# Attention followed by a mixture of experts on one core: group loads moved away from the last turns, one block for three expert stages, six slots instead of four

### Which function is being tuned?

```python
def reference(x, ...):
    xn = layernorm(x)
    return x + attention(xn) + ffn(xn)

def attention(x, qkv_w, qkv_norm_w, proj_w, proj_norm_w, norm_w, s):
    h = rmsnorm(x, qkv_norm_w)
    q, k, v = split(h @ ternary(qkv_w).T)            # 16 heads of 32, chunks of 128 tokens
    for each chunk:                                  # S is carried from chunk to chunk
        scores = (q @ k.T) * mask                    # mask = exp(-s * (t - t')), causal
        o = 32**-0.5 * (scores @ v + (q * exp(-s * t)) @ S)
        S = exp(-s * 128) * S + (k * exp(-s * (128 - t))).T @ v
    return rmsnorm(rmsnorm(o, norm_w), proj_norm_w) @ ternary(proj_w).T

def ffn(x, w_gate, w_gate_up, w_down, w_sh_gate_up, w_sh_down):
    probs = softmax(x @ w_gate)                      # 8 experts
    top2, ids = top_k(probs, 2);  top2 /= sum(top2)
    routed = sum over the two experts e: top2[e] * (silu(x @ G[e]) * (x @ U[e])) @ D[e]      # inner size 256
    shared = (silu(x @ Gs) * (x @ Us)) @ Ds          # inner size 1024
    return routed + shared
```

### Which lines change?

- The load of group 1 is issued in setup, behind the transposes of `hT`. In the last step both `turn_y` are issued first and the loads of groups 2 and 3 behind them, each still behind its wait on `split`. In the last step VectorE makes two pieces of group 1's low part, not three, ahead of the second `y_low`.
- The three expert stages become functions for each engine and run one after the other in a single block. The PSUM tensors `yp` and `rp` are shared by the stages, a new `rat` goes with them, and PE gets waits of its own where a stage takes a bank over from the one before.
- `XG` and `XH` go from 4 to 6; the four new slots lie in parts of the second half of `raw`. The first four tiles are gathered and turned as before, in the first shared stage; later gathers wait for the last routed expert's `split`, and in the routed stage a transpose is issued five tiles ahead instead of three.

```diff
@@ setup, SyncE
                     sp.dma_start_transpose(hT[:, u], hs[:, u].rearrange("p a c -> p (a c)")).then_inc(hT_in[u], 16)
+                load_group(sp, {"raw": raw, "raw_in": raw_in, "sgu": sgu, "sdn": sdn}, 1)
@@ attention, SyncE, step
                 elif front:
-                    load_group(sp, k, 1)
                     sp.wait_ge(S["hl_ready"], 2 * NCH)
                     load_group(sp, k, 0)
...
                 for u in range(B):
                     turn_y(u, q, par)
-                    if not front:
-                        sp.wait_ge(split, PIECES * (u + 1))
-                        load_group(sp, k, u + 2)
+                if not front:
+                    for g in range(2, GROUPS):
+                        sp.wait_ge(split, PIECES * (g - 1))
+                        load_group(sp, k, g)
@@ attention, VectorE, last_step
                 y_low(0, q, par)
-                low_group(1, range(0, 3))
+                low_group(1, range(0, 2))
                 y_low(1, q, par)
-                low_group(1, range(3, PIECES))
+                low_group(1, range(2, PIECES))
@@ experts
-        XG = 4
-        xg = raw[:, 0, 0:XG].bitcast(F16)
+        XG = 6
+        xg = [raw[:, b, i].bitcast(F16) for b, i in ((0, 0), (0, 1), (0, 2), (0, 3), (1, 2), (1, 3))]
...
-        XH = 4
-        xh = [raw[:, b, i].bitcast(F16).rearrange("p (k t) -> p k t", t=P) for b, i in ((0, XG), (0, XG + 1))]
+        XH = 6
+        xh = [raw[:, b, i].bitcast(F16).rearrange("p (k t) -> p k t", t=P) for b, i in ((0, 4), (0, 5))]
         xh += [k["xh_more"][:, i] for i in range(2)]
+        xh += [raw[:, 1, i].bitcast(F16).rearrange("p (k t) -> p k t", t=P) for i in (4, 5)]
+        EARLY = 4
...
+        yp = [c.enter_context(nc.psum_tensor(f"yp{i}", [P, DIM], F32)) for i in range(2)]
+        rp = c.enter_context(nc.psum_tensor("rp", [P, 2, TT * EXPERTS], F32))
+        rat = c.enter_context(nc.psum_tensor("rat", [P, FT, P], F32))
@@ shared, SyncE, end of the first half
-                                for r in range(XH):
-                                    turn(sp, r, S["sp_passed"])
+                            for r in range(EARLY):
+                                turn(sp, r)
@@ shared, TensorE, before the down matmuls
                                 if g == 0 and not first:
                                     pe.wait_ge(S["y_read"], B * (n - 1) + u + 1)
+                                elif g == 0 and half == 1:
+                                    pe.wait_ge(rows_read, SLOT_TILES)
@@ shared, GpSimd
                         pool.wait_ge(split, PIECES * (GROUPS + EXPERTS - 1))
                         pool.wait_ge(slot_in, 16)
-                        for r in range(2 * XG):
+                    for r in range(EARLY + XG):
+                        if r == EARLY:
+                            pool.wait_ge(split, PIECES * (GROUPS + EXPERTS))
                         if r >= XG:
                             pool.wait_ge(turned[r - XG], 16)
                         gather(pool, r)
@@ routed
-                at = [c.enter_context(nc.psum_tensor(f"rat{i}", [P, FT, P], F32)) for i in range(2)]
-                yp = [c.enter_context(nc.psum_tensor(f"ryp{i}", [P, DIM], F32)) for i in range(2)]
+            at = [rp[:, 0].rearrange("p (f t) -> p f t", f=FT), rat[:]]
@@ routed, SyncE
+                turn(sp, EARLY)
                 for r in range(SLOT_TILES):
-                        if XH <= r + 3 < SLOT_TILES:
-                            wait_apart(sp, S["gu_full"], r + 3 - XH + 1, S["sp_passed"])
-                            turn(sp, r + 3, S["sp_passed"])
+                    if r + XH - 1 < SLOT_TILES:
+                        wait_apart(sp, S["gu_full"], max(r, 1), passed)
+                        turn(sp, r + XH - 1)
                     store(r)
@@ routed, GpSimd
-                    for r in range(2 * XG, SLOT_TILES):
+                for r in range(EARLY + XG, SLOT_TILES):
                         pool.wait_ge(turned[r % XH], 16 * ((r - XG) // XH + 1))
                         gather(pool, r)
@@ routed, TensorE, tile
                         if r > 1:
                             pe.wait_ge(S["y_ready"], r - 1)
+                        elif r == 0:
+                            pe.wait_ge(y_reads[0], B * HALF)
@@ experts, end
-        shared(0)
-        routed()
-        shared(1)
+        stages = [shared(0), routed(), shared(1)]
+        block = c.enter_context(nc.Block())
+
+        @block.sync
+        def _(sp):
+            for stage in stages:
+                stage["sync"](sp)
...
```

More of the change, by code:

```diff
@@ L1568, in experts, with turn @@
         rows_full = sem(c, "rows_full")
-        def turn(sp, r, passed):
+        rows_read = sem(c, "rows_read")
+        slot_in = sem(c, "slot_in")
+        passed = sem(c, "passed")
+        y_reads = []
+        yp = [c.enter_context(nc.psum_tensor(f"yp{i}", [P, DIM], F32)) for i in range(2)]
+        rp = c.enter_context(nc.psum_tensor("rp", [P, 2, TT * EXPERTS], F32))
+        rat = c.enter_context(nc.psum_tensor("rat", [P, FT, P], F32))
+        def turn(sp, r):
             wait_apart(sp, xg_in[r % XG], 16 * (r // XG + 1), passed)
-            sp.dma_start_transpose(xh[r % XH], xg[:, r % XG]).then_inc(turned[r % XH], 16)
+            sp.dma_start_transpose(xh[r % XH], xg[r % XG]).then_inc(turned[r % XH], 16)
         def expert_of(pe, r):
@@ L1584, in gather @@
         def gather(pool, r):
-            pool.indirect_dma_start(out=xg[:, r % XG], out_offset=None, in_=xs_dram,
+            pool.indirect_dma_start(out=xg[r % XG], out_offset=None, in_=xs_dram,
                                     in_offset=bass.IndirectOffsetOnAxis(ap=slots[:, r, 0:1], axis=0)
@@ new lines, in run_steps, with unit, early @@
+            def run_steps(eng, step):
+                step(0, 0, True, False)
+                step(0, 1, False, False)
+                with eng.Fori(1, HALF // 2 - 1) as q:
+                    step(q, 0, False, False)
+                    step(q, 1, False, False)
+                step(HALF // 2 - 1, 0, False, False)
+                step(HALF // 2 - 1, 1, False, True)
+            def unit(q, par, g):
+                return GROUPS * (2 * q + par) + g
+            def early(q, par):
+                return isinstance(q, int) and 2 * q + par < 2
@@ new lines, in pieces, with sync, load, raw_routed @@
+            def pieces(g, late_only):
+                if late_only:
+                    late = g - GROUPS // 2
+                    return range(late * PIECES // 2, (late + 1) * PIECES // 2) if late >= 0 else ()
+                more = PIECES - GROUPS
+                return range(g + min(g, more), g + 1 + min(g + 1, more))
+            def sync(sp):
+                def load(q, par):
+                    n = 2 * q + par
+                    if half == 0 or not (isinstance(n, int) and n == 0):
+                        load_tokens(sp, half, par, n + n0)
+                    if half == 1:
+                        sp.dma_start(x1o[:, par], at_step(x1_steps, n)).then_inc(xo_in[par], 16)
+                def raw_routed(q, par):
+                    e = 2 * q + par
+                    wait_apart(sp, split, PIECES * (e + GROUPS - 1), passed)
+                    sp.dma_start(raw[:, par, 0:KT], at_step(rgu, e)).then_inc(raw_in[par], 16)
+                    sp.dma_start(raw[:, par, KT:], at_step(rdn, e)).then_inc(raw_in[par], 16)
+                    sp.sem_inc(raw_in[par], 16)
+                if half == 0:
+                    for u in range(B):
+                        sp.wait_ge(x1_out[u], 16 * NCH)
+                    sp.dma_start(x1[:, 0], x1_steps[0]).then_inc(x1_in[0], 16)
+                    raw_routed(0, 0)
+                else:
+                    load(0, 0)
+                def step(q, par, first, last):
+                    n = 2 * q + par
+                    q1, p1 = (q, 1) if par == 0 else (q + 1, 0)
+                    if half == 0 and not last:
+                        raw_routed(q1, p1)
+                    if half == 0:
+                        if last:
+                            sp.wait_ge(slot_out, 16 * TOPK * TT)
+                            sp.dma_start(slots[:], slot_dram.rearrange("(a p) b -> p a b", p=P)).then_inc(slot_in, 16)
+                            for r in range(EARLY):
+                                turn(sp, r)
+                    if not last:
+                        if not first:
+                            wait_apart(sp, S["y_read"], B * n, passed)
+                            if half == 1:
+                                sp.wait_ge(S["old_ready"], B * n)
+                        load(q1, p1)
+                    if first and half == 0:
+                        sp.wait_ge(const_ready, 1)
+                        sp.dma_start(slot_dram.rearrange("(p a) b -> p (a b)", p=P), blank[:]).then_inc(blank_out, 16)
+                    if half == 1:
+                        for u in range(B):
```

(180 more changed lines are left out.)

788 lines of the change are left out of this document (286 added, 502 removed).

### What does the profiler show before the change?

The page is one execution under the profiler, slowest core; times in us unless marked ns, Lnnn a source line. Parts: engine busy times, 40 slices in busy tenths (PEclk is TensorE's granted clock), DMA queues, the critical chain, the costliest instruction groups (busy, mean ns, idle before and its releaser), DMA issues. The chain is left out here.

```text
span 1260.9 us, 29255 instructions
## 1 busy us (share of the span) xinstructions
PE 1200.6 (95%) x10768; PEld 812.0 (64%) x10768; DVE 664.4 (53%) x1410; ACT 477.9 (38%) x1031; POOL 493.3 (39%) x432
## 2 busy tenths in 40 slices
PE   3899999999999779999999899999999999999998
PEld 3676677677677557777777444444444577777776
DVE  7998889898898578633333322222222233333333
ACT  6454555555555462322222233333333311111111
POOL 3366655665676210344410222222222044444443
PEclk9999999999999889999999999999999999999999
DMA  8388888788878674344432777788888544444443
GB/s 284 97 241 197 206 226 244 187 221 231 222 204 219 204 212 156 87 124 94 111 109 23 182 193 191 192 195 182 190 184 193 123 156 152 151 151 152 151 153 110
DMA packets 269373, 217.40 MB, mean 172 GB/s; under 512 B 196784, under 2 KB 203056, under 8 KB 269296
## 3 DMA queue, kind: packets, MB, share of 16 engines
q1 hardware_dynamic: 255344, 180.03, 54.3%
q0 software_dynamic: 12848, 35.47, 10.3%
q10 hardware_dynamic: 1104, 0.81, 0.2%
HBM read 115.97 MB, written 56.51 MB: 137 GB/s over the span
## 5 line engine op out<-in xcount | busy, mean ns | idle before, releaser
L596 PE MATMUL sc<-x,WG 128*128 128x256 f16 x3072 | 346.0, 273 | 0.3 <-PEq L2099 0.3
L596 PEld LDWEIGHTS sc<-x,WG 128*128 128x128 f16 x3072 | 300.6, 98 | 48.6 <-issue 0.8
L1609 PE MATMUL yp<-WD,work 128*128 128x512 f16 x768 | 176.2, 379 | 1.4 <-DVE work L2016 1.0
L1586 POOL DMA_INDIRECT raw<-xs_dram,slots x71 | 67.3, 948 | 280.2 <-DMA raw<-raw 127.0
L2011 DVE SCALAR_TENSOR_TENSOR work<-sc,up_inv,work 128x512 f32<-128x512 f32 x63 | 47.3, 750 | 244.4 <-ACT work L1844 244.2
L1844 ACT ACTIVATE work<-sc,gate_inv 128x512 f32<-128x512 f32 x63 | 43.3, 687 | 303.4 <-PE sc L596 299.9
L1609 PEld LDWEIGHTS yp<-WD,work 128*128 128x128 f16 x768 | 74.8, 98 | 79.8 <-DVE work L2016 2.3
L864 PE MATMUL ring<-WG 128*128 128x256 f16 x1024 | 120.9, 275 | 2.0 <-PEq L264 2.0
L2084 POOL DMA_INDIRECT raw<-y_dram,gidx x64 | 63.6, 994 | 130.3 <-DVE gidx L2000 113.2
L2221 DVE TENSOR_TENSOR work<-rat,work 128x256 f16<-128x256 f32 x71 | 30.1, 424 | 155.5 <-ACT work L2198 155.5
L1602 PE MATMUL sc<-WG,raw 128*128 x432 | 104.8, 379 | 6.6 <-PEq L1620 3.4
(11 more groups left out here) (263 smaller groups left out, 1749.7 us busy)
## 6 DMA issues: line engine op xcount, KB each, us to landing
y_dram<-raw SPq DMA_DIRECT2D x71, 256.0 KB
WD<-in_L_attn_x SPq DMA_DIRECT2D x16, 512.0 KB, 4.5
work<-in_L_ffn_w_gate_up SPq DMA_DIRECT2D x16, 512.0 KB, 4.7
xs_dram<-WG SPq DMA_DIRECT2D x16, 512.0 KB, 3.7
xT_dram<-x SPq DMA_DIRECT2D x16, 512.0 KB, 2.7
WG<-in_L_attn_x SPq DMA_DIRECT2D x16, 512.0 KB, 5.4
x_dram<-WG SPq DMA_DIRECT2D x32, 256.0 KB, 2.1
x<-xT_dram SPq DMA_DIRECT2D x16, 512.0 KB, 7.5
```

Source lines behind the costliest of these rows:

```text
L596: ins = pe.matmul(gu[:, h, f * 2 * P:(f + 1) * 2 * P].rearrange("p (u t) -> p u t", u=2), w[:, kk, b, part * P:(part + 1) * P], x[:, :, a ...
L1586: pool.indirect_dma_start(out=xg[:, r % XG], out_offset=None, in_=xs_dram, in_offset=bass.IndirectOffsetOnAxis(ap=slots[:, r, 0:1], axis=0 ...
L1609: ins = pe.matmul(y[:], act_hl[a][:, f, :], w[:, f, b, :] if len(w.shape) == 4 else w[:, 0, f, b, :], start=(first and f == 0 and (a, b) = ...
```

### How long did it take before?

| | |
|---|---|
| time, median of 3 runs | 1262.44 us (1262.18 to 1265.57) |
| profiled execution, its own time | 1262.65 us |
| its span in the trace | 1260.9 us |
| TensorE matmul busy | 1200.6 us, 95% |
| VectorE, GpSimd, ScalarE busy | 53%, 39%, 38% |
| DMA moved | 217.40 MB, mean 172 GB/s |

### What was predicted before the run?

TensorE is busy 95% of the span, so only its idle time can be won. 4.5 + 3 + 1 + 3.4 + 2.5 = 14.4 us, taken as 13.5 us, gives 1249 us, range 1243 to 1255.5 us.

### What happened to the run time?

The kernel now needs 1.1% less time.

| | before | after |
|---|---|---|
| time, median | 1262.31 us (1260.25 to 1265.57, 4 runs) | 1250.74 us (1246.92 to 1251.52, 4 runs) |
| ratio after/before, 95% interval | | 0.9893 (0.9864 to 0.9922) |
| profiled execution, its own time | 1262.65 us | 1251.17 us |
| its span | 1260.9 us | 1249.4 us |
| TensorE matmul busy | 1200.6 us | 1198.6 us |

What follows compares the result with a forecast made beforehand.

Steps and rivals of the forecast that it cites:

- the 0.9 us that the forecast took off its sum: Allowance for losses to VectorE's and ScalarE's chains in the last two steps: 14.4 us summed, 13.5 us taken.
- third term: Block border before the routed rows: its cost of 3.4 us goes.
- First term: Last but one step, near 418 us: with group 1 loaded in setup, the projection's 5.76 us wait shrinks; 4.5 us counted.
- 1 us for the clock: Projections behind long waits took 3.58 and 3.41 us against 1.90 us; shorter waits may give back 1 us.
- Second term: Last step, both transposes first: second projection's wait falls 4 us, groups 2 and 3 load later; 3 us counted.
- Fourth term: Routed rows: six slots take most of TensorE's 3.3 us of waits for turned rows; 2.5 us counted.
- The other way out that the forecast named: Routed tiles: early transposes crowd out result stores, adding 18 us, ending at 1267 us; slower by over 0.3%: chance 0.03.

### Why was the prediction right, and which of its terms were not?

The forecast was 1249 us, and the kernel took 1250.74 us. The total was right, and in part by luck. One of the five terms had the wrong sign, which put the forecast gain 5.9 us too high. Most of that was made up by 3.5 us in the attention loop, which the change doesn't touch, and by the 0.9 us that the forecast took off its sum. The terms as the traces measure them make 8.0 us, which would have been 1254 us.

**The main cause.** Two parts made most of the gain of 11.6 us: 6.0 us and 3.5 us in the traces. Group 1's load (1.5 MB) no longer stands in front of the transpose that TensorE waits for in the last step but one. And the expert stages no longer meet at a block border, where TensorE waited 3.4 us. With the load moved alone the kernel took 1254.45 us against 1263.20 us (ratio 0.9953, 0.9926 to 0.9980). With the single block alone it took 1257.66 us against 1263.29 us (0.9953, 0.9929 to 0.9978). With the load put back in the changed kernel it took 1255.46 us, and with three blocks put back 1263.25 us, against 1250.74 us. The last is more than the border's own price; why stands under the third term.

**First term, the load ahead of the transpose: 4.5 us, and 1 us for the clock. Right.** The forecast was that with 1.5 MB less in front of it the transpose lands earlier by about what the DMA engines need for them. From the last router result to the gate and up matmuls of the last step, three traces with the load in the old place took 24.8, 24.8 and 25.3 us, and five with it in setup 18.4 to 19.2 us. The means differ by 6.0 us. TensorE's wait fell from 5.76 to 1.81 us, and the eight matmuls behind it from 3.58 to 1.90 us, and the granted clock of 410 to 425 us went from 0.87 to 1.00. The Trainium skill, in "DMA: Bandwidth & Descriptors", section "Queues, rings and completion order", says that each DMA engine takes its descriptors in the order of the ring, though a later one may finish its write first. By that rule a transpose behind 3 MB of loads waits for them, and the trace agrees: with 1.5 MB less ahead the wait is 3.95 us shorter, near the 4.7 us that the forecast worked out from 318 GB/s. The load in setup, counted as free, shows no price: the first router result comes at 52.6 to 53.5 us in the three traces without it there and at 52.5 to 53.8 us in the five with it.

**Second term, both transposes of the last step ahead of the loads of groups 2 and 3: 3 us. Wrong, it costs 2.9 us.** The forecast took the 4 us by which the second projection's wait should fall and took 1 us off for the later loads. The step went wrong where it took the wait that shrank as the gain and discounted the chain behind it too little. The second projection does wait 3.5 us less (5.83 to 2.32 us). But in the kernel after, group 2's load is issued 4.2 us after the first transpose (439.90 and 435.68 us) instead of 1.3 us after it (445.81 and 444.53 us). ScalarE gets the data later (448.38 us, against 445.88 us in the changed kernel with the loads put back between the transposes) and has about 8 us of conversion of groups 2 and 3 to do, from 448.38 to 456.40 us, without another wait. It now ends the attention block, and TensorE, which finished early, waits 6.55 us at the border. That idle time has a price of its own. The windows view of the kernel after, around the border (window, its length, busy us and number of instructions of TensorE's matmuls, its weight loads, VectorE, ScalarE and GpSimd, then clock, DMA share, GB/s):

```profile
450.00:457.00 7.00, 0.45 (x3) 0.14 (x2) 5.61 (x9) 6.72 (x12) 0.33 (x3) 0.90 0.45 164
457.00:462.00 5.00, 5.00 (x13) 1.77 (x12) 4.93 (x10) 3.44 (x4) 1.78 (x6) 0.50 0.79 239
```

and of the changed kernel with the loads put back between the transposes:

```profile
450.00:457.00 7.00, 6.67 (x53) 5.17 (x51) 5.20 (x9) 4.51 (x8) 0.47 (x4) 0.91 0.28 103
457.00:462.00 5.00, 5.00 (x38) 3.53 (x37) 4.97 (x9) 3.22 (x4) 1.63 (x5) 1.00 0.73 249
```

In the first, TensorE is idle for 6.5 of 7 us while ScalarE is busy for 6.72 us, and in the next 5 us its clock is 0.50, which is 1.2 GHz; in the second it is 1.00, which is 2.4 GHz. The counts of matmuls, 13 and 38, overstate this, as most of the 38 have half the columns; the same twelve down matmuls took 5.28 and 2.75 us. In the last step the four traces with the new order took 28.9 to 30.5 us, and the four with the old order 26.5 to 27.2 us; the means, 29.7 and 26.9 us, differ by 2.9 us. The change with the old order in this step took 1249.18 us (1248.76 to 1252.02), so the reorder gave nothing that a time shows; that it costs 2.9 us is shown by the traces only. The Trainium skill, "TensorE: Matmul & The Clock Gate", Part 1, says that the clock is 1.2 GHz after idle time and 2.4 GHz once TensorE is busy again; these windows agree.

**Third term, the block border before the routed rows: 3.4 us. Right.** The stretch from the first routed matmul to the first transpose of activations, which holds the border, took 7.4 us before and 3.9 us after, 3.5 us less. With group 1's load moved alone it took 8.3 us, since the clock fell behind the border there. The second border is worth 0.1 us, which the forecast left out: from the first matmul of the second shared stage to the end the three traces with the border took 257.0 us and the five without it 256.9 us. What it also missed is what sets a border's price, and so that the parts depend on each other. At this border all engines wait for GpSimd, whose drain ends 6.0 us after its last gather (712.07 and 706.12 us in the trace before), while TensorE was ready at 709.1 us. With six slots six gathers instead of four follow the first four in this stage, and all six wait for the last expert's split. In the changed kernel with three blocks the last one ends 5.5 us after the first routed matmul starts, instead of 0.2 us before it. TensorE waits 9.3 us for it there, and the changed kernel is no faster than before (1263.25 us). At the second border GpSimd's drain had ended long before, and TensorE waited 0.3 us.

**Fourth term, six slots for gathered and turned rows instead of four: 2.5 us. Too large, and not separated by the times.** The waits for turned rows fell from 3.3 us to 0.4 us in the two traces. But four traces with four slots had 3.3, 3.6, 0.0 and 0.0 us of them. With the cost of the first border taken off (what the stretch from the first routed matmul to the first transpose has above 3.9 us), the routed stage took 293.9, 295.4, 291.6 and 290.4 us with four slots, 292.8 us in the mean, and 291.4 to 291.7 us with six. So the slots give 1.3 us on average of these few traces, which with four slots are up to 5 us apart and with six 0.3 us. With four slots put back the changed kernel took 1251.45 us, 0.7 us more. The other way out that the forecast named, that transposes issued further ahead crowd out the stores of the results, shows in the trace, but at no cost. ScalarE, which writes the buffer that is stored, waits for stores that have not landed; from 705 to 1000 us, in the kernel after:

```profile
ACT raw L2193 <- DMA y_dram<-raw: 6.7, 3, 2.6
```

In the trace before there is no such wait. It comes at three of the 71 tiles, all before 731 us, and TensorE's waits show nothing of it.

**What isn't explained by the change.** The terms as measured make 6.0 - 2.9 + 3.5 + 0.1 + 1.3 = 8.0 us, and the medians differ by 11.6 us. The rest, 3.6 us, matches what the attention loop (from the first to the sixteenth reduction of the router's logits) took less in the two traces: 362.2 against 358.7 us. The change doesn't touch the loop's own text. The load in setup is not the reason: two kernels without it took 357.5 and 357.1 us in the loop, the least of all eight traces. What goes with the loop's time is how long VectorE waits for the loaded `x`. From 100 to 400 us, its line in the waits view of the kernel before:

```profile
DVE WG L1181 <- DMA WD<-in_L_attn_x: 12.3, 11, 1.9
```

and of the kernel after:

```profile
DVE WG L1183 <- DMA WD<-in_L_attn_x: 5.1, 9, 1.2
```

In the other six traces this wait was 9.4, 9.2, 8.0, 6.8, 4.7 and 3.0 us, at loop times of 360.0, 360.3, 360.1, 359.0, 357.1 and 357.5 us. Whether kernels other than the one before are faster here by chance, or by where their data and code lie, was not tried and stays open. Nor do the traces tell what the slower executions of a kernel spend their time on. The single block alone ran from 1250.06 to 1263.56 us in ten executions, and the traced one was the fastest.

### What carries over to other kernels?

A transfer's place in the order of issue is a cost: put what the busiest engine waits for ahead of bulk loads, or issue the bulk load in a stage where the DMA engines are less busy. Before moving a load behind something, follow its own chain to the next point where all engines meet; here 3.5 us won at one wait came back as 6.6 us at the border, and the lower clock behind it made the sum negative. A border costs what the last engine needs to be done with its work, here GpSimd with its gathers: look up which engine that is before you price it, and decide on the border and on work that runs ahead of it together.

### What did the runs show of the hardware that was not expected?

The clock's price is seen in whole instructions. After 6.55 us of idle TensorE the same twelve matmuls took 5.28 instead of 2.75 us, after 3.99 us 5.15 us, and after 0.33 us 2.75 us. After waits of 1.8 us the eight projection matmuls kept 1.90 us; after 5.3 to 5.9 us they took 3.4 to 3.6 us. Between these the wait alone doesn't tell. After 2.32 us the eight matmuls took 1.90 us in the kernel after, and after 2.35 us 3.40 us in the changed kernel with four slots. After the block border six matmuls took 1.47 us behind a wait of 3.38 us in the kernel before, and 2.74 us behind one of 3.03 us with group 1's load moved alone.

GpSimd was not done when its last indirect gather was: at the block border its drain ended 6.0 us after that gather in the trace before, and 6.1 us after it with three blocks put back in the changed kernel, and only then did the other engines go on.

Loop steps with the same text took between 357.1 and 362.2 us in eight traces, a difference of 5.1 us, nearly as much as the largest single part of this change brings (6.0 us). Medians of kernels whose executions lie up to 13.5 us apart showed the load's move and the single block, but not the reorder or the slots. Stretches between fixed points of the trace showed smaller parts: the one from the last router result to the gate and up matmuls of the last step took 18.4 to 19.2 us with the load in setup and 24.8 to 25.3 us with it in the old place, without overlap.
